# Gathers of the experts' rows in five steps instead of four, and results taken up tile by tile

## The diff under test

The gathers begin at step 11 and go in five steps, of 2, 2, 2, 1 and 1 tiles (4, 4, 4, 2 and 2 gathers, one tile being two gathers), with a semaphore for each step. A result is taken up one step after its tile's gathers or right behind its combination, whichever is later: tiles 4 and 3 in step 12, 5 and 2 in step 13, 6 in step 14, 1 in step 15, then 7 and 0 each behind its own combination after the last step. The order of the tiles (4, 3, 5, 2, 6, 1, 7, 0) and the work are the same.

```diff
--- before.py
+++ after.py
@@ -187,8 +187,8 @@
 WS1 = 5
 NEARLY = (G - 1) * GT
 ROWS = B * T
-GATHER_AT = 12
-GATHERS = 2
+GATHER_AT = 11
+GATHERS = (2, 2, 2, 1, 1)
 OUT_TILES = sorted(range(NT), key=lambda t: max(UNITS.index((0, t)), UNITS.index((1, NT - 1 - t))))
 HALF_U = NU // 2
 ROOTS = [(range(2), range(NT // 2))] + [(range(d, d + 1), range(c, c + 1)) for d, c in UNITS[HALF_U:]]
@@ -220,7 +220,13 @@
 
 
 def gathers_at(u):
-    return OUT_TILES[GATHERS * (u - GATHER_AT):GATHERS * (u - GATHER_AT + 1)] if u >= GATHER_AT else []
+    z = u - GATHER_AT
+    return OUT_TILES[sum(GATHERS[:z]):sum(GATHERS[:z + 1])] if z >= 0 else []
+
+
+def results_at(u):
+    step = lambda n, t: max(HALF_U + 2 + n, next(s for s in range(NU) if t in gathers_at(s)) + 1)
+    return [t for n, t in enumerate(OUT_TILES) if step(n, t) == u]
 
 
 def conv_names(u):
@@ -1441,7 +1447,7 @@
             root1_ready, yh_ready, scaled_ready = sem("root1_ready"), sem("yh_ready"), sem("scaled_ready")
             late_ready, back_ready = sem("late_ready"), sem("back_ready")
             w1_loaded = [sem(f"w1_loaded{z}") for z in range(WS1)]
-            rows_back = [sem(f"rows_back{z}") for z in range(-(-NT // GATHERS))]
+            rows_back = [sem(f"rows_back{z}") for z in range(len(GATHERS))]
             xr_loaded = [sem(f"xr_loaded{z}") for z in range(2)]
             g_stored = [sem(f"g_stored{z}") for z in range(2)]
 
@@ -1863,13 +1869,13 @@
                         pool.indirect_dma_start(xs1_d, bass.IndirectOffsetOnAxis(ap=pos1_i[:, n:n + 1], axis=0),
                                                 xn2_all[:, n // NT, n % NT, :], None).then_inc(scattered1, 16)
 
-                    def gather(t):
+                    def gather(t, z):
 
                         for b in range(B):
                             n = b * NT + t
                             pool.indirect_dma_start(g_all[:, b, t, :], None, eo_d,
                                                     bass.IndirectOffsetOnAxis(ap=back1_i[:, n:n + 1], axis=0)
-                                                    ).then_inc(rows_back[OUT_TILES.index(t) // GATHERS], 16)
+                                                    ).then_inc(rows_back[z], 16)
 
                     def decay(u):
                         d, c = UNITS[u]
@@ -1977,7 +1983,7 @@
                             for z in range(2):
                                 pool.wait_ge(g_stored[z], 16 * len(range(z, NQ1, 2)))
                         for t in gathers_at(u):
-                            gather(t)
+                            gather(t, u - GATHER_AT)
                     for n in roots_at(NU):
                         roots(n)
 
@@ -2192,8 +2198,8 @@
 
                     def result(t):
                         done1(dve, "s", t)
-                        z = OUT_TILES.index(t) // GATHERS
-                        dve.wait_ge(rows_back[z], 16 * B * len(OUT_TILES[GATHERS * z:GATHERS * (z + 1)]))
+                        z = next(z for z in range(len(GATHERS)) if t in gathers_at(GATHER_AT + z))
+                        dve.wait_ge(rows_back[z], 16 * B * GATHERS[z])
                         then(dve.tensor_tensor(fin[:, t, :, :], fin[:, t, :, :], g_all[:, :, t, :], ALU.mult))
                         x_t = x_all[:, t // GT::NG, t % GT, :]
                         dve.tensor_tensor(x_t, x_t, fin[:, t, :, :], ALU.add).then_inc(out_ready, 1)
@@ -2225,12 +2231,13 @@
                             collect(q)
                         for t in out_at(u):
                             combined(t)
-                        for t in gathers_at(u - 1):
+                        for t in results_at(u):
                             result(t)
-                    for t in out_at(NU) + out_at(NU + 1):
-                        combined(t)
-                    for t in gathers_at(NU - 1):
-                        result(t)
+                    for u in range(NU, NU + 2):
+                        for t in out_at(u):
+                            combined(t)
+                        for t in results_at(u):
+                            result(t)
 
 
 def layouts(i):
```

## The program it belongs to

```python
xn = _layernorm(x, axis=-1)
s = out_fwd(xn) + flip(out_bwd(flip(xn, 1)), 1)        # y @ out_w.T of each direction
# in each direction y is first gated and scaled by the root of its mean square:
y = y * silu(z)
y = y * rsqrt(mean(y * y, -1) + EPS) * norm_w
# the experts:
h = gelu(einsum('th,ehi->tei', xn, W1) + b1)           # only the expert of argmax(xn @ W_router) counts
g = silu(layer_norm(h_of_expert @ Wo + bo + xn, gamma, beta))
x = x + s * g
```

## Baseline

| what | value |
|---|---|
| time, median of three | 685.15 us |
| time of the profiled execution | 684.64 us |
| its span | 682.8 us |
| PE (TensorE) busy | 620.9 us, 91% |
| DVE (VectorE) busy | 429.4 us, 63% |
| ACT (ScalarE) busy | 329.5 us, 48% |
| POOL (GpSimd) busy | 276.6 us, 41% |
| granted TensorE clock, mean | 0.96 of full speed |
| a gather, g_all (16 of them) | 953 ns on POOL, 0.30 us between two; 2.6 us to landing |
| first pair of results on DVE (four operations) | 642.70 to 646.59 |
| last pair of results on DVE | 678.57 to 680.24 |
| the last squares on ACT | end at 668.43 |
| output product of one tile on PE (16 matmuls), from 639.47 and from 651.96 | 2.05 us, 3.50 us |

### Its profile

One profiled execution on the slowest core, in us unless ns is written; L12 is line 12 of the kernel. 1 busy time (PEld: TensorE's weight loads), 2 busy tenths in 40 slices (PEclk: granted clock), 3 DMA queues, 4 the chain that ended last, 5 costly groups with the idle time before them and its releaser, 6 DMA issues.

```text
span 682.8 us, 15941 instructions
## 1 busy us (share of the span) xinstructions
PE 620.9 (91%) x6020; PEld 503.1 (74%) x6020; DVE 429.4 (63%) x1159; ACT 329.5 (48%) x794; POOL 276.6 (41%) x298
## 2 busy tenths in 40 slices
PE   4997999999999999999999999676999999999954
PEld 2546998469999549999755898564887787878744
DVE  6279860574432275443069867669687877899972
ACT  3463324744353664444475342144775865844420
POOL 3000187501111001111054454276484684886883
PEclk9899899999999999999999999967999999999985
DMA  8920141205677003665013010011512301000111
GB/s 266 314 68 1 40 177 44 73 1 139 205 215 217 3 1 102 206 204 163 10 35 117 17 33 16 2 58 48 157 33 78 80 22 38 17 13 2 32 47 48
DMA packets 49036, 57.04 MB, mean 84 GB/s; under 512 B 5825, under 2 KB 38593, under 8 KB 48961
## 3 DMA queue, kind: packets, MB, share of 16 engines
q1 hardware_dynamic: 45888, 49.73, 24.5%
q0 software_dynamic: 3072, 6.30, 3.1%
HBM read 41.26 MB, written 14.75 MB: 82 GB/s over the span
## 4 chain that ended last, share of the span: by engine, by line
PE 63%; DVE 16%; ACT 9%; POOL 5%; issue 4%; DMA 1%; SPq 0%; POOLq 0%; DVEq 0%; ACTq 0%
PE bank L650 8%; PE bank L775 7%; PE bank L656 7%; PE bank L765 6%; PE bank L706 4%; PE bank L674 4%; PE bank L698 3%; PE bank L723 3%; PE bank L1641 3%; ACT h1T L1799 2%; PE bank L1653 2%; POOL xs_sorted L1057 2%; PE bank L685 2%; PE bank L714 2%; PE bank L663 2%
## 5 line engine op out<-in xcount | busy, mean ns | idle before, releaser
L1026 POOL TENSOR_TENSOR og_g<-o_g,gate 128x512 f32<-128x512 f32 x32 | 40.7, 1272 | 260.3 <-DVE o_g L1207 145.8
L894 ACT ACTIVATE hT<-bank,we 128x128 f32<-128x128 f32 x156 | 44.9, 385 | 77.5 <-PE bank L765 77.5
L656 PE MATMUL bank<-xT,wqkv 128*128 128x512 f32 x128 | 62.9, 615 | 0.0
L1312 DVE TENSOR_SCALAR ebuf<-ebuf 128x512 f32<-128x512 f32 x64 | 28.2, 440 | 54.1 <-ACT ebuf L954 54.1
L1222 DVE TENSOR_TENSOR obuf<-bank,we 128x128 f32<-128x128 f32 x39 | 11.2, 287 | 72.3 <-PE bank L775 72.3
L1176 DVE TENSOR_TENSOR sm<-bank,causal 128x512 f32<-128x512 f32 x64 | 41.1, 684 | 17.7 <-PE bank L674 17.7
L954 ACT ACTIVATE ebuf<-bank 128x512 f32<-128x512 f32 x64 | 38.0, 597 | 25.8 <-PE bank L656 22.3
L985 POOL DMA_INDIRECT xn<-eo_sorted,posi x32 | 32.2, 1005 | 30.3 <-DMA eo_sorted<-obuf 21.3
L775 PE MATMUL bank<-we,hT 128*128 128x128 f32 x312 | 43.4, 282 | 0.0
L765 PE MATMUL bank<-xTr_all,we 128*128 128x128 f32 x312 | 41.2, 275 | 0.0
L863 ACT ACTIVATE qT<-bank 128x512 f32<-128x512 f32 x32 | 19.4, 608 | 44.4 <-PE bank L714 44.4
(11 more groups left out here) (322 smaller groups left out, 1551.6 us busy)
## 6 DMA issues: line engine op xcount, KB each, us to landing
we<-in_we SPq DMA_DIRECT2D x39, 578.0 KB, 4.0
w<-in_we SPq DMA_DIRECT2D x19, 258.0 KB, 3.1
xs_sorted<-zero_t SPq DMA_DIRECT2D x1, 4096.0 KB, 25.6
xs_sorted<-zero_t SPq DMA_DIRECT2D x1, 2496.0 KB, 13.2
eo_sorted<-obuf SPq DMA_DIRECT2D x39, 64.0 KB, 3.8
xTr_all<-xs_sorted SPq DMA_DIRECT2D x9, 256.0 KB, 4.1
wqkv<-in_w_qkv SPq DMA_DIRECT2D x2, 768.0 KB, 7.7
xr<-xs_sorted SPq DMA_DIRECT2D x19, 64.0 KB, 1.9
```

What stands on the lines that cost most here:

```text
L656: filled0(pe.matmul(o[:, :], wqkv[:, c:c + P], xT[:, g, :], start=True, stop=True), "qk", g, j)
L894: m = act.activation(hT[:, t % 2, i, :], psum0("eh", t)[:, i * P:(i + 1) * P], ACT.Gelu, bias=bias[:, i:i + 1])
L1026: pool.tensor_tensor(og_g[:, :, :], o_g[:, :, :], gate[:, :, p * P:(p + 1) * P], ALU.mult).then_inc(og_ready, 1)
```

## Expected

The prediction took the kernel's end as one chain over the engines, waiting for GpSimd in the tail. Gains of 5.8 us less 3.9 us for the pair of results gave 1.9 us, so 683.2 us, range 679.8 to 686.0.

## On the chip

Change in run time: -0.42%.

The changed kernel took 681.64 us (median of 16 runs, 678.97 to 683.52) and the kernel before 684.49 us (16 runs, 682.02 to 686.02): ratio 0.9958, 95% interval 0.9944 to 0.9972. It is 2.9 us faster, 0.42%. The forecast was 683.2 us against 685.15, a gain of 1.9 us.

The account below looks back on a forecast made before the run.

Parts of the forecast that it names:

- a gain of 5.8 us: Kernel's tail: last rs 5.0 us sooner from two pairs of gathers taken out, plus 0.8 us from tile 7's result.
- the pair of results brought forward: Pair of results on VectorE, now ahead of two conv blocks: costs 3.9 us once more, nearly all on the chain.
- the tail waits for gathers on GpSimd: Kernel's end: TensorE stands 5.36 us for yg and 3.59 us for rs, both behind gathers on GpSimd.
- each pair of gathers taken from the last two steps brings 2.5 us, 5.0 in all: Last two steps, two gathers each instead of four: yg starts 2.5 us sooner, the last rs 5.0 in all.
- GpSimd's products would come about 2 us late: Where gathers move one step forward: GpSimd idles 3.07 us, so 5.0 us of gathers delay its products about 2 us.
- these 2 us cost nothing: After the gathers moved forward: TensorE's next need of GpSimd's products leaves about as much room as their 2 us delay.
- tile 7's result ahead of the last combination brings 0.8 us: Kernel's end: taking tile 7's result ahead of the last combination takes a further 0.8 us from the end.
- the clock might fall in both steps and make the kernel slower: TensorE stalls in both steps, products of a whole step take 1.7 times as long: 688 us; chance of slower 0.18.

## Looking back

### Why the prediction was right on the time, and wrong on its ground

The kernel got 2.9 us faster (681.64 against 684.49 us, ratio 0.9958), because four of the sixteen gathers, 5.0 us of GpSimd's time, begin a step sooner, in a stretch in which GpSimd would have waited 3.1 us. From the first gather to the gating of the last step's y GpSimd works almost without a gap (0.3 us at most), and the end of the kernel stands behind it. With a start no sooner and just as few gathers in the last two steps (6, 6, 2 and 2) the kernel took 682.94 against 684.29 us, and in its trace, from one of its slower executions, the last rs even came 0.5 us later than before; with the gathers as in the change and all results but tile 7's left where they had been it took 680.41 us.

That the time came out inside the range is in part luck. The forecast was a gain of 5.8 us less a cost of 3.9, and both terms were too large: of the 5.0 us of gathers taken from the end only 3.1 could be gained, and the pair of results brought forward cost about 0.7 us by the trace. The two errors, 1.9 and 3.2 us, work against each other.

- **That the tail waits for gathers on GpSimd** was right. TensorE's waits of 5.36 us for yg and 3.59 us for rs became 1.55 and 2.75.
- **That each pair of gathers taken from the last two steps brings 2.5 us, 5.0 in all**, holds only if the engine can put them where it was idle. 5.0 us of gathers came forward and filled 3.1 us of idle time, so at most 3.1 of the 5.0 could be a gain. The forecast saw this: it said that GpSimd's products would come about 2 us late. They did, 1.95 us at the next xdt.
- **The step that failed** is the next one, that these 2 us cost nothing, as TensorE's need of the products leaves about that much room. TensorE did have the room in that step (it did not wait for xdt), but GpSimd itself did not: with no gap until the last steps it carried the lateness to the end. Counted from its last product ahead of the changed part, it was 2.7 us late at the gathers of step 12 and of step 14 alike, and yg of the last step began 0.2 us later than before, not 2.5 us sooner.
- **That the pair of results brought forward costs its 3.9 us again on VectorE, nearly all on the chain**: the pair did take 4.4 us, and TensorE did wait 2.21 us for conv. But putting the results back saved only 1.0 us at the last rs (and 680.41 against the change's 681.64 us in time, each against its own runs of the kernel before: 0.9941 and 0.9958, intervals that overlap). Of it 0.66 us stands already at the gathers of step 12, and it is the stretching of GpSimd's own products beside the results: xE 1.32 instead of 1.06 us, yg 1.45 and 1.33 instead of 1.28 and 1.27, xD 1.22 instead of 1.04. So where the forecast put 3.9 us on VectorE and nothing on GpSimd, the trace has 1.9 us of lateness and 0.7 us of disturbance, both on GpSimd.
- **That tile 7's result ahead of the last combination brings 0.8 us**: alone it measured 0.6 us in the trace, and nothing that the times can tell (683.63 against 684.29 us, ratio 0.9992, interval 0.9978 to 1.0006). In the changed kernel it also has a price: it runs from 670.32 to 671.19 beside the last ms and rs on GpSimd, which took 0.40 and 0.91 us there and 0.21 and 0.71 in the kernel before, where no result runs beside them.
- **That the clock might fall in both steps and make the kernel slower**: TensorE's granted clock was 0.84 of full speed from 639.4 to 650.4, after it had idled 2.21 us, and 1.00 in the next stretch, to 661.6. The output product took 2.71 and then 2.05 us, where in the kernel before it had been 2.05 and then 3.50. In these two steps the fall moved and was not doubled. Behind them the next output product took 3.34 us (from 661.74, at 0.58) where it had taken 2.03, and the one after it 1.95 instead of 2.85. TensorE waited 1.55 us for yg between the two.

Sum by the trace, from GpSimd's last product ahead of the changed part: 5.0 us fewer gathers at the end, less 1.9 us late, 0.7 us disturbed and 0.2 us for the last ms, is 2.2; 2.2 us were measured at the last rs, and 1.0 us more behind it (the result order, and a last product of 3.42 instead of 3.76 us). That is 3.2 us, of which 0.57 us were lost ahead of the changed part in this one execution.

That results and GpSimd's products stretch each other agrees with the Trainium skill, SBUF — State Buffer, section "Who interferes with whom": a VectorE instruction with two inputs in SBUF contends with a GpSimd instruction that reads SBUF. Both results' operations (fin times g_all, x_all plus fin) are of that kind, and took 0.42 us alone; three of the four of the first pair took 1.17 to 1.49 us in step 12.

### What to carry to other kernels

Before work is moved along an in-order engine to get it out of a late step, look at that engine's idle time between the old and the new place: without any, the work is passed on to whatever stands behind it, and only idle time that the new place reaches is gained. A wait of another engine that gets shorter is no gain in itself; look whether the awaited instruction came sooner (here TensorE's wait for yg fell by 3.8 us while yg began no sooner). And when such a filling works, the second helping may not: with the first gathers two steps sooner instead of one, the time stayed where it was (680.36 and 680.41 us, both with late results), as GpSimd then waited 2.33 us for conv's data, behind a pair of results on VectorE.

### What the runs showed of the hardware

- A gather of 128 rows holds GpSimd 0.95 us and 0.30 us more to the next, 20 us for sixteen, while its data lands 2.6 us after the issue. For a busy GpSimd it is the issue that costs.
- In the six traces 25 of the result operations on VectorE took 0.92 to 2.96 us instead of 0.42. Each of them ended 0.27 to 0.30 us after a 128x512 product of GpSimd had ended; the one of 2.96 us (643.23 to 646.19) had two of these products beside it, the second one ending at 645.90.
- The stretching goes both ways and unevenly: over one pair of results VectorE's four operations took 4.4 us where a pair with little beside it takes 1.7, and GpSimd's four products 0.7 us more in all.
- The output product of 16 matmuls took 2.0 us in stretches with a granted clock of 1.00 and 3.3 to 3.8 us with 0.50 to 0.58. The kernel's last one ran at 1.00 where TensorE had idled 0.88 us ahead of it (2.03 us) and at 0.50 to 0.55 where it had idled 2.75 and 3.59 us (3.42 and 3.76 us); in the run with 6, 6, 2 and 2 gathers it ran at 0.50 after 0.31 us of idle time, behind a product that had itself run at 0.50. So a shorter wait late in the kernel can take 1.4 us off the product behind it, or not; in the one trace where it did, 1.3 us of it did not reach the end of the kernel.
